# Forming the first attention's queries, keys and values: half-width low parts read from PSUM, keys first, values in ring banks

### What is the reference?

```python
x = x + _L0_conv_ref(_gn(x), ...)
x = x + _L1_conv_ref(_gn(x), ...)        # the first attention
...
def _L1_conv_ref(x, Wq, bq, Wk, bk, Wv, bv, Wo, bo):
    q = jnp.einsum('bcn,dc->bnd', xf, Wq) + bq
    k = jnp.einsum('bcn,dc->bdn', xf, Wk) + bk[:, None]
    v = jnp.einsum('bcn,dc->bdn', xf, Wv) + bv[:, None]
    energy = jnp.einsum('bnd,bdm->bnm', q, k)
    attn = jax.nn.softmax(energy, axis=-1)
    out = jnp.einsum('bcj,bij->bci', v, attn)
    ...
```

### Which lines change?

The full copies of queries and keys (`qk1_full`) go. Keys are projected first, then queries, each in two halves of 512 columns that are handed on one by one. ScalarE writes only the high part, a half at a time. VectorE forms the low part straight from the PSUM bank, as (bank + bias) - high part, also by halves, and releases the bank. The values are projected into two ring banks instead of bank "0". The attention starts when the keys and the first half of the queries are ready, waits for the second half at its fifth tile, and for the values at the first weighing.

```diff
@@ -229,6 +229,8 @@
         take(0, claims("start", 0, step))
     for p in range(B):
         for n in range(G_HOOKS):
+            if n == CONV_HOOKS + 9:
+                take(p, [("v1", 0), ("v1", 1)])
             steps(p, n, (("rear", 0, REAR_PLACES, 3), ("layer3", 0, LAYER3_PLACES, 2), ("gating", 1, GATE_B_PLACES, 2),
                          ("gating", 0, GATE_A_PLACES, 1), ("experts", 0, EXPERTS_A_G_PLACES, 1)))
         for n in range(X_HOOKS):
@@ -355,7 +357,6 @@
         q1, k1 = (nc.alloc_sbuf_tensor_at(name, [P, N], F32R, offset=kT_end - 4 * N * (2 - n)) for n, name in enumerate(("q1", "k1")))
         vt = sb("vt", [P, NT, C])
         tnF, tnTF = sb("tnF", [P, NT, C]), sb("tnTF", [P, N])
-        qk1_full = [vt[:, :, :].rearrange("p a b -> p (a b)"), thirds[:, 0:N]]
 
 
         tokA, tokC, tokD = (sb(n, [P, NT, C]) for n in ("tokA", "tokC", "tokD"))
@@ -1006,13 +1007,17 @@
             def mid0(m, step):
                 if step in (1, 3):
                     group(m, "F", "gn1", "1", step // 2)
-                elif step in (7, 8, 9):
+                elif step in (7, 8):
                     if step == 7:
                         pe.wait_ge(sem("gn1_xn"), at(m, 1, 1))
-                    if step < 9:
-                        product(("0", "1")[step - 7], const(("wq1", "wk1")[step - 7]), xn, "proj1")
-                    else:
-                        tiles("0", xn, const("wv1"), "v1")
+                    bank, w = (("0", const("wk1")), ("1", const("wq1")))[step - 7]
+                    claim(bank)
+                    for h in range(2):
+                        cols = slice(512 * h, 512 * h + 512)
+                        pe.matmul(psum[bank][:, cols], w, xn[:, cols], start=True, stop=True).then_inc(sem("proj1"), 1)
+                elif step == 9:
+                    for h in range(2):
+                        half_tiles(SHARED[image(m), "v1", h], xn, const("wv1"), h, "v1")
 
             def mid1(m, step):
                 if step in (0, 9):
@@ -1046,8 +1051,7 @@
 
             def attention(m, a, queries, keys, side, early=nothing):
                 if a == 0:
-                    pe.wait_ge(sem("qk1_kept"), at(m, 2, 2))
-                    pe.wait_ge(sem("v1_kept"), at(m, 1, 1))
+                    pe.wait_ge(sem("qk1_kept"), at(m, 4, 3))
                 else:
                     pe.wait_ge(sem("qk2_kept"), at(m, 4, 4))
                     pe.wait_ge(sem("v2_kept"), at(m, 2, 2))
@@ -1061,6 +1065,8 @@
 
                 def weigh(j):
                     bank = SHARED[image(m), "pv", a, j]
+                    if a == 0 and j == 0:
+                        pe.wait_ge(sem("v1_kept"), at(m, 2, 2))
                     pe.wait_ge(sem("probT_kept"), inst(m, a, 2 * NT, 2 * j + 2))
                     claim(bank)
                     for t in range(NT):
@@ -1070,6 +1076,8 @@
                 for j in range(NT + 3):
                     early(3 * j)
                     if j < NT:
+                        if a == 0 and j == NT // 2:
+                            pe.wait_ge(sem("qk1_kept"), at(m, 4, 4))
                         claim(str(j % 2))
                         for h in range(2):
                             last = pe.matmul(pair[j % 2][:, h * 512:(h + 1) * 512], queries[:, j * P:(j + 1) * P],
@@ -1365,13 +1373,11 @@
             def mid0(m, step):
                 if step in (8, 9):
                     n = step - 8
-                    bank = ("0", "1")[n]
-                    bias = const(("bq1", "bk1")[n])
-                    act.wait_ge(sem("proj1"), at(m, 2, n + 1))
-
-                    act.activation(qk1_full[n], psum[bank], ACT.Identity, bias=bias)
-                    released(act.activation((q1, k1)[n][:, :], psum[bank], ACT.Identity, bias=bias), bank)
-                    act.drain().then_inc(sem("qk1_high"), 1)
+                    bank, dst, bias = (("0", k1, "bk1"), ("1", q1, "bq1"))[n]
+                    for h in range(2):
+                        cols = slice(512 * h, 512 * h + 512)
+                        act.wait_ge(sem("proj1"), at(m, 4, 2 * n + h + 1))
+                        act.activation(dst[:, cols], psum[bank][:, cols], ACT.Identity, bias=const(bias)).then_inc(sem("qk1_high"), 1)
 
             def mid1(m, step):
                 if step in (7, 16):
@@ -1669,15 +1675,23 @@
                 elif step in (9, 10):
 
                     n = step - 9
-                    dve.wait_ge(sem("qk1_high"), at(m, 2, n + 1))
-                    for lo, hi in (((64, 128),), ((32, 64), (96, 128)))[n]:
-                        part = (q1, k1)[n][lo:hi, :]
-                        dve.tensor_tensor(part, qk1_full[n][lo:hi, :], part.bitcast(F32), ALU.subtract)
-                    dve.drain().then_inc(sem("qk1_kept"), 1)
+                    bank, dst, bias = (("0", k1, "bk1"), ("1", q1, "bq1"))[n]
+                    for h in range(2):
+                        cols = slice(512 * h, 512 * h + 512)
+                        dve.wait_ge(sem("qk1_high"), at(m, 4, 2 * n + h + 1))
+                        for lo, hi in (((32, 64), (96, 128)), ((64, 128),))[n]:
+                            part = dst[lo:hi, cols]
+                            last = dve.scalar_tensor_tensor(part, psum[bank][lo:hi, cols], const(bias)[lo:hi, :], part.bitcast(F32),
+                                                            ALU.add, ALU.subtract)
+                        if h:
+                            released(last, bank)
+                        dve.drain().then_inc(sem("qk1_kept"), 1)
                 elif step == 11:
-                    dve.wait_ge(sem("v1"), at(m, 1, 1))
-                    released(dve.tensor_tensor(vt[:, :, :], tiled("0", NT), over_tiles(const("bv1")), ALU.add), "0")
-                    dve.drain().then_inc(sem("v1_kept"), 1)
+                    for h in range(2):
+                        bank = SHARED[image(m), "v1", h]
+                        dve.wait_ge(sem("v1"), at(m, 2, h + 1))
+                        released(dve.tensor_tensor(vt[:, 4 * h:4 * h + 4, :], tiled(bank), over_tiles(const("bv1"), 4), ALU.add), bank)
+                        dve.drain().then_inc(sem("v1_kept"), 1)
 
             def layer_stats(m, w, name, src, parts, part, rows):
                 s = stat[w]
```

### What did one profiled run look like?

The page is one execution under the profiler, slowest core; times in us unless marked ns, Lnnn a source line. Parts: engine busy times, 40 slices in busy tenths (PEclk is TensorE's granted clock), DMA queues, the critical chain, the costliest instruction groups (busy, mean ns, idle before and its releaser), DMA issues.

```text
span 2324.2 us, 35883 instructions
## 1 busy us (share of the span) xinstructions
PE 1879.3 (81%) x10992; PEld 1487.5 (64%) x10992; DVE 1492.3 (64%) x3449; ACT 1039.7 (45%) x1773; POOL 558.3 (24%) x535
## 2 busy tenths in 40 slices
PE   4877869787888878887888878887888878859849
PEld 1655648565766667675766667665767668756736
DVE  2355645767657875678657875677757775685363
ACT  3133317521846245741746345741747326534323
POOL 0000030213231423233230423233140432232130
PEclk7889989987999989998999989998899979979969
DMA  7900674157455946578455956567455945531510
GB/s 260 218 11 18 160 201 123 60 133 195 132 153 155 196 151 174 155 166 204 136 157 150 199 153 174 159 159 188 139 164 148 193 143 161 168 105 58 149 31 10
DMA packets 259912, 337.51 MB, mean 145 GB/s; under 512 B 29552, under 2 KB 191840, under 8 KB 259424
## 3 DMA queue, kind: packets, MB, share of 16 engines
q1 hardware_dynamic: 243648, 297.70, 48.4%
q0 software_dynamic: 14336, 29.39, 4.5%
q10 hardware_dynamic: 1696, 7.66, 0.8%
HBM read 267.56 MB, written 67.08 MB: 144 GB/s over the span
## 4 chain that ended last, share of the span: by engine, by line
PE 33%; issue 19%; DVE 16%; ACT 9%; DMA 6%; DVEq 5%; SPq 5%; POOL 5%; ACTq 3%; POOLq 0%
PE pair L948 5%; PE pair L1067 4%; POOL gotten L808 3%; PE pair L935 3%; ACT L1433 2%; PE pair L861 2%; DVE dist L1642 2%; PE pair L1115 2%; PE pair L1235 2%; PE pair L1160 2%; DMA dist<-hats 2%; PE pair L1225 2%; ACT hidden_sb L1433 2%; ACT L1405 2%; PE pair L881 2%
## 5 line engine op out<-in xcount | busy, mean ns | idle before, releaser
L948 PE MATMUL pair<-dist,thirds 128*128 128x256 f32 (+6 forms) x1440 | 297.5, 358 | 60.6 <-DVE dist L1642 54.2
L948 PEld LDWEIGHTS pair<-dist,thirds 128*128 128x128 f32 x1440 | 257.7, 204 | 110.3 <-DVE dist L1642 57.8
L1067 PE MATMUL pair<-vt,dist 128*128 128x128 f32 x2048 | 269.2, 288 | 32.4 <-DVEq L1745 30.5
L1067 PEld LDWEIGHTS pair<-vt,dist 128*128 128x128 f32 x2048 | 254.8, 202 | 54.4 <-DVEq L1745 47.0
L808 POOL DMA_INDIRECT gotten<-ys,row x224 | 229.4, 1024 | 130.5 <-issue 65.8
L1433 ACT ACTIVATE hidden_sb<-pair,wring 128x128 f32<-128x128 f32 x644 | 184.8, 368 | 157.9 <-PE pair L1115 152.6
L1642 DVE TENSOR_TENSOR dist<-dist,prob 128x1024 f32<-128x1024 f32 x144 | 173.9, 1223 | 90.1 <-DMA prob<-hats 41.8
L1115 PE MATMUL pair<-turned_sb,wring 128*128 128x128 f32 x1288 | 184.4, 287 | 36.2 <-DVEq L1796 17.4
L1115 PEld LDWEIGHTS pair<-turned_sb,wring 128*128 128x128 f32 x1288 | 166.7, 199 | 73.2 <-DVEq L1796 37.5
L796 POOL DMA_INDIRECT xs<-tnB,row x112 | 109.1, 974 | 319.3 <-DVEq L1927 286.8
L1751 DVE TENSOR_REDUCE nmax<-pair 128x1 f32<-128x1024 f32 x128 | 156.6, 1224 | 40.0 <-PE pair L1075 29.3
(11 more groups left out here) (256 smaller groups left out, 3141.9 us busy)
## 6 DMA issues: line engine op xcount, KB each, us to landing
dist<-hats SPq DMA_DIRECT2D x576, 128.0 KB, 4.5
wring<-wa SPq DMA_DIRECT2D x161, 321.0 KB, 3.4
wring<-wb SPq DMA_DIRECT2D x161, 321.0 KB, 3.6
prob<-hats SPq DMA_DIRECT2D x288, 128.0 KB
hats<-dist SPq DMA_DIRECT2D x40, 512.0 KB, 4.0
ys<-by SPq DMA_DIRECT2D x70, 256.0 KB, 2.5
blocks_sb<-xs SPq DMA_DIRECT2D x28, 512.0 KB, 7.0
blocks_sb<-xs SPq DMA_DIRECT2D x14, 448.0 KB, 8.1
```

Of the source, the lines that this page charges most:

```text
L948: last = pe.matmul(pair[0][:, a:b], z[k // 3 % 2][:, c, k % 3, :], rhs(a, b), start=bank not in opened, stop=final, skip_group_check=True)
L1067: last = pe.matmul(psum[bank][:, 0:P], prT[j % 2][:, t, :], vt[:, t, :], start=(t == 0), stop=(t == NT - 1))
```

### How fast was the old version?

| what | before |
|---|---|
| median of 3 runs | 2330.2 us (2320.06 to 2333.6) |
| profiled execution | 2326.01 us, span 2324.2 us |
| busy | PE 81%, PEld 64%, DVE 64%, ACT 45%, POOL 24% |
| chain that ended last | PE 33%, issue 19%, DVE 16%, ACT 9%, DMA 6% |
| DVE copy or addition from PSUM, 128 x 512 | 0.69 us |
| ACT activation from PSUM, 128 x 512 | 0.60 us |
| PE idle before the first energies, image at 838 us | 3.75 us |

### What happened to the run time?

Faster: a run takes 0.5% less time than it did.

Over ten runs each, the kernel before took 2326.51 us (2320.06 to 2335.88) and the changed kernel 2314.36 us (2311.07 to 2326.92). The ratio is 0.995, 95% interval 0.993 to 0.9971: 0.5% faster, 12 us between the medians, and 7 to 16 us by the interval.

What follows compares the result with a forecast made beforehand. It took one chain through four engines to bound the kernel where the change acts, with VectorE binding the first maximum. Six times 1.7 plus two times 3.5 is 17 us, 15 taken: 2315 us, range 2299 to 2331.

Steps and rivals of the forecast that it cites:

- the two outcomes: Whole kernel against the one before: faster by over 0.5% had chance 0.60, within 0.5% had 0.30.
- The step on the two waits: VectorE before subtracting queries and keys: waits of 1.60 and 1.07 us close, about 1.0 comes back, first maximum 1.7 earlier.
- The step on the first two images: Images without gating beside them: VectorE waits far longer for the queries there, so each gains some 3 to 4 us.
- The step that the earlier energies give little: Attention start: energies start earlier still, but VectorE binds the first row maximum, so this gives little; no size given.
- The clock: TensorE's shorter idle stretch may save a little of the low clock; left out of the sum, no size given.
- The rival: Attention side work: values hold two ring banks, TensorE waits 3 to 4 us per image, 2343 us; slower had 0.10.
- From the maximum to the end: Path after the first row maximum: most of the 17 us gained there should reach the end, taken as 15.

### Why was the prediction right?

It forecast 2315 us, 15 us under the 2330.2 us of the first three runs; over ten runs each the kernels took 2326.5 and 2314.4 us, a gain of 12 us. The 0.5% lies on the border between the two outcomes to which it gave 0.60 and 0.30.

**The main cause.** The changed kernel is 0.5% faster because VectorE no longer stands still between its side work and the low parts of queries and keys. Before, it waited 23.0 us in eight images for ScalarE's two full-width passes over the queries and 9.6 us for those over the keys; after, 6.2 us, all in the first two images. In the six images with gating beside them VectorE's row of work sets the first row maximum, and this came 1.5 us earlier on the mean (16.9 to 15.4 us after the normalised input); in the first two it came 3.8 us earlier (14.3 to 10.5). That is 16.4 us at the first maximum, and 12 us at the end. Two runs show which part of the change it is. With the whole part on queries and keys kept and the values handled as before, the time was 2316.5 us, ratio 0.9925; with the values' part alone on the kernel before it was 2339.5 us, ratio 1.0054. And with some 1.55 us of more work for VectorE in each image, by adding the value bias twice, the gain was gone: 2327.4 us. Which piece closes the waits is not unique: with full widths the ratio was 0.9952, with ScalarE's copies put back 0.9949, with queries first 0.9933. Whether keys first alone would do was not tried.

**The step on the two waits** said that both would close in an image with gating beside it, 2.7 us, against about 1.0 us of more work by narrower instructions, 1.7 us net. Both waits closed in all six such images, and the net was 1.5 us, but this is near by two errors that offset each other. The waits had been 3.1 us on the mean of the six images (2.7 in the one looked at), and the narrower instructions cost 1.6 us: 1.0 us of busy time (12.93 to 13.95 us from the normalised input to the maximum) and 0.6 us of gaps between four more instructions. The half-width subtraction from the bank took 0.75 us, not 0.69, and ScalarE's half pass 0.69 us, not 0.60. The Trainium skill, Perfetto Trace Analysis, section Optimizing Scalar/DVE Operations, gives VectorE an access overhead of some 125 ns on PSUM that each instruction pays, and puts the profiled latency at about twice that. The trace lies near the first figure: two half additions of 0.69 us against one of 1.22 leave 0.16 us for the second instruction.

**The step on the first two images** said that their longer wait for the queries (23.0 us over eight against 1.60 in the image looked at) would give 3 to 4 us each. Measured 3.8 us each. The guess where the long waits lie was right: 6.06 us in each of the two, of which 2.9 us, for the first half of the keys, are left. One thing it did not have: there the maximum did wait for the energies, 1.38 us before and nothing after. With nothing else for VectorE to do, each piece counts by itself, 0.7 to 1.6 us: with full widths the first maximum came at 11.6 us, with the copies put back at 11.3, with queries first at 12.1 and 11.6, with the values as before at 11.3 and 11.2, against 10.5.

**The step that the earlier energies give little** held in the six images with gating beside them. TensorE's wait before the first energies, 31.3 us over eight images, looked like the largest prize, and the change took nearly all of it, but most of it came back behind them. Who waited for whom (us, times, longest), before and then after; L1075 and L1083 are the energies, L1115 and L1123 the expert product behind them:

```profile
PE pair L1075 <- DVEq L1680: 31.3, 8, 4.2
...
PE pair L1115 <- DVEq L1796: 17.4, 22, 1.8
```

```profile
PE pair L1123 <- DVEq L1810: 41.0, 27, 4.5
...
PE pair L1083 <- DVEq L1688: 1.1, 3, 0.5
```

The energies no longer wait (31.3 to 1.1 us), but the expert product behind them waits for a VectorE copy that stands behind the row maximum (17.4 to 41.0 us). Of the 30.2 us that left the one wait, 23.6 stand in the other. Putting the values' wait back ahead of the energies cost no measurable time (2316.5 us).

**The clock** was left out of the sum. TensorE's busy time did fall, from 1879.3 to 1866.7 us for the same 10992 instructions, at a granted clock of 0.914 against 0.908 in the profiled executions. This is not what made the kernel faster: with the value bias added twice TensorE was busy for 1865.1 us and the kernel took 2327.4 us; and with ScalarE's copies put back the ten runs had a mean granted clock of 0.913, as had the kernel before beside them, and were 0.5% faster than it. How the idle stretch and the clock moved in the image at 838 us: work of each engine, the granted clock of TensorE and the DMA share in two stretches, ahead of and behind its first maximum, before:

```profile
core 0: us, PE busy (x) PEld busy (x) DVE busy (x) ACT busy (x) POOL busy (x), PEclk, DMA share, GB/s
844.50:852.90 8.40, 4.65 (x30) 4.14 (x29) 6.62 (x10) 3.78 (x4) 0.00 (x0) 0.84 0.14 36
852.90:864.50 11.60, 11.29 (x72) 10.21 (x73) 8.90 (x17) 9.22 (x19) 0.00 (x0) 0.82 0.19 48
```

and after:

```profile
835.00:843.40 8.40, 5.96 (x39) 4.46 (x37) 7.17 (x14) 3.03 (x4) 0.00 (x0) 1.00 0.38 98
843.40:855.00 11.60, 9.59 (x54) 9.08 (x55) 7.55 (x15) 9.07 (x18) 0.00 (x0) 0.71 0.09 23
```

The expert product of that image, before and then after, in the timelines:

```profile
855.16 2.81 PE L1115 MATMUL pair<-turned_sb,wring 128*128 128x128 f32 x16
```

```profile
845.35 3.79 PE L1123 MATMUL pair<-turned_sb,wring 128*128 128x128 f32 x16 [3.32 <-DVEq L1810]
```

Before, TensorE idled 3.75 us and ran the first energies at the lower level of 1.2 GHz (0.84 and 0.82 on the mean of the stretches). After, it is at 2.4 GHz up to the maximum (1.00), idles 3.3 us behind the energies, and the clock falls there instead (0.71), so sixteen expert products take 3.79 us where they took 2.81. The lead of 1.1 us that this image had at the first row maximum is gone at the third (21.94 us after the normalised input against 21.98). The other images are less clear: on the mean of the six with gating, the clock of such stretches rose from 0.84 to 0.96 ahead of the maximum and fell from 0.80 to 0.77 behind it, where it fell in three images, hardly moved in one and rose in two. The Trainium skill, TensorE: Matmul & The Clock Gate, in its part on the clock gate, says that the throttled state is the default and activity releases it; the trace of this image agrees: the lower level set in toward the end of the idle stretch (at 850.1 us before, at 844.4 after) and went once TensorE had been at work again (at 857.0 and 851.2).

**The rival** was that the values, in two of the four ring banks, make TensorE wait in the side work, for 2343 us. It did not come true. In the changed kernel TensorE waited for the release of those banks 2.8 us in six places in all, and giving the banks back did not change the time measurably (2316.5 us). With the values' part alone on the kernel before, the time did go to 2339.5 us. TensorE waited for the release of the values' banks nowhere in its profile; 18.4 of the 18.8 us between the two profiled executions lie in the stretches of the next images' sampling, some 12 of them in waits for loads of interpolation weights (54.0 against 41.8 us). The cause of that is open, and the other users of the ring, whose banks were dealt out anew, were not followed.

**From the maximum to the end.** The forecast took 15 of 17 us; 12 of 16.4 arrived. They did not arrive as a fixed lead, image by image. By the profiles, the eight stretches from the normalised input to the last maximum of the second attention became 19.1 us shorter: 9.2 us in images 0 and 1, 1.5 us in images 2 to 4 together, 8.5 us in images 5 to 7. All other stretches together became 6.3 us longer (1168.9 to 1175.1 us). They took 1175 to 1182 us in the five kernels with the early maximum and 1172 us with the value bias added twice (1186.5 with the values' part alone, which fits neither), so some of the loss may belong to the earlier front; but a single late load of interpolation weights is worth about 5 us, there is one profile of each kernel, and how much is the change's is not settled.

### What carries over to other kernels?

Where several engines hand a small result on ahead of a long stage, find the one whose own work has no gap left but its waits for the others; its waits and its instructions are what counts. Here 16.4 us taken off ahead of the first maximum were worth 12 us at the end, and some 12.4 us of work put back on that engine cost 13. If several edits close the same wait (half widths, a pass less, another order), one of them more or less may make no difference where that engine is busy beside it; here each showed only in the two images in which it was idle. An idle stretch on another engine, however long it looks, is a reading of what it waits for next: remove the wait and look for it behind the next instruction.

### What did the runs show of the hardware?

- Splitting a VectorE addition of 128 x 1024 from PSUM (1.22 us) in two of 0.69 us costs 0.16 us. A subtraction with one operand in PSUM and an fp32r result took 0.75 us for 512 columns, with 32 partitions (0.751) as with 64 (0.756), so two instructions on 32 partitions cost twice one on 64.
- ScalarE's pass over 512 columns with a bias took 0.687 us, and 1.107 to 1.115 us over 1024: two halves cost 0.26 to 0.27 us more than one whole.
- In the image at 838 us, TensorE's lower clock moved with its idle stretch: 3.75 us of idling ahead of the first energies became 3.3 us behind them, and the lower level moved from the first energies (1.19 us a pair against 0.73) to the expert products (3.79 us for sixteen against 2.81). Over six images the stretch behind the maximum lost little (0.80 to 0.77).
- VectorE's wait for loads of interpolation weights (`prob<-hats`), which no edit touches, differed from 41.8 to 54.0 us between the profiles of eight kernels, as much as the whole effect. The kernel before has the lowest figure and the changed kernel 45.6 us; with one profile of each, a part for the change is not ruled out.
- Executions of one kernel with a lower granted clock took longer, by about 1 us for 0.001 over the runs of all kernels here; between the kernel before (mean 0.913 in 23 runs) and the changed kernel (0.915 in ten) that is about 2 of the 12 us. Which of the two, clock or time, leads is not shown.
